# Attention across heads: the rotation on GpSimd alone, sixteen exponentials with the maximum as bias, weights in PSUM, GpSimd's products in four pieces

**Profiler page.** How to read it: one execution, slowest core, us unless ns; L and a number is a source line. 1 busy time by engine, 2 the same in 40 slices (tenths; PEclk the granted TensorE clock), 3 DMA queues, 4 the chain that set the end, 5 groups by cost and what they waited for, 6 DMA issues and landing times.

```text
span 1342.4 us, 29960 instructions
## 1 busy us (share of the span) xinstructions
PE 1079.5 (80%) x9736; PEld 845.4 (63%) x9737; DVE 846.5 (63%) x2025; ACT 598.0 (45%) x1599; POOL 819.1 (61%) x1056
## 2 busy tenths in 40 slices
PE   3889998898899529999947888778778752999992
PEld 1455555554555319999935677667667652999991
DVE  2587888788789313333329999999999951333333
ACT  1377777676777405555522222212212111555551
POOL 6665576865953435555547768687687742555551
PEclk9999999999999759999966877776777785999996
DMA  7000000000000075666610001000000007666666
GB/s 253 26 2 2 10 16 13 18 10 19 18 10 11 27 146 167 189 187 183 182 52 16 17 16 33 5 28 16 2 15 14 5 28 147 179 184 189 185 172 188
DMA packets 97894, 99.95 MB, mean 74 GB/s; under 512 B 13696, under 2 KB 67640, under 8 KB 97798
## 3 DMA queue, kind: packets, MB, share of 16 engines
q1 hardware_dynamic: 80390, 78.05, 21.4%
q0 software_dynamic: 9728, 16.95, 3.8%
q10 hardware_dynamic: 7680, 3.70, 1.5%
HBM read 76.36 MB, written 25.41 MB: 76 GB/s over the span
## 4 chain that ended last, share of the span: by engine, by line
PE 49%; DVE 17%; issue 13%; POOL 11%; ACT 5%; DMA 3%; POOLq 1%; SPq 1%; DVEq 0%; ACTq 0%
PE bank L989 9%; POOL rows_out L779 7%; PE bank L824 6%; PE bank L835 5%; PE bank L1344 5%; PE bank L1383 5%; PE bank L1304 4%; PE bank L1325 2%; PE bank L1299 2%; PE bank L1362 2%; DVE QK L1065 2%; POOL SETTLE L778 1%; DVE VAR L462 1%; DVE PX L1537 1%; DMA PT<-rows_out 1%
## 5 line engine op out<-in xcount | busy, mean ns | idle before, releaser
L800 ACT ACTIVATE QT<-bank,B 128x128 f32<-128x128 f32 x704 | 201.3, 368 | 216.8 <-PE bank L824 216.8
L779 POOL DMA_INDIRECT rows_out<-Y,XI x176 | 175.1, 995 | 91.5 <-POOL SETTLE L778 77.8
L1482 ACT ACTIVATE PT<-bank 128x512 f32<-128x512 f32 x320 | 189.8, 601 | 66.6 <-PE bank L1325 65.8
L824 PE MATMUL bank<-XIT,PT 128*128 128x128 f32 x1408 | 198.6, 285 | 4.3 <-issue 4.3
L835 PE MATMUL bank<-W,QT 128*128 x1408 | 186.3, 275 | 1.2 <-DVE Y L883 1.2
L989 PE MATMUL bank<-PT,IDF 128*128 128x128 f32 x1024 | 180.2, 357 | 4.0 <-DVE PT L1125 4.0
L824 PEld LDWEIGHTS bank<-XIT,PT 128*128 128x128 f32 x1408 | 174.5, 195 | 10.5 <-issue 8.7
L989 PEld LDWEIGHTS bank<-PT,IDF 128*128 128x128 f32 x1024 | 174.5, 270 | 7.9 <-DVE PT L1125 5.9
L835 PEld LDWEIGHTS bank<-W,QT 128*128 128x128 f32 x1408 | 171.3, 192 | 1.6 <-issue 1.6
L878 DVE COPY XIT<-bank 128x128 f32<-128x128 f32 x176 | 51.4, 292 | 172.7 <-PE bank L818 171.8
L936 POOL TENSOR_TENSOR PT<-PT 128x2048 f32<-128x2048 f32 x32 | 154.3, 4822 | 2.5
(11 more groups left out here) (206 smaller groups left out, 2120.1 us busy)
## 6 DMA issues: line engine op xcount, KB each, us to landing
PT<-in_w_dram SPq DMA_DIRECT2D x176, 256.0 KB
XI<-rows_in SPq DMA_DIRECT2D x176, 65.0 KB
W<-in_w2pack_dram SPq DMA_DIRECT2D x4, 1536.0 KB, 13.4
PT<-rows_out SPq DMA_DIRECT2D x24, 256.0 KB, 3.5
rows_out<-Y,XI POOLq DMA_INDIRECT x176
X<-in_h_dram SPq DMA_DIRECT2D x8, 256.0 KB, 5.1
rows_in<-XG,POS POOLq DMA_INDIRECT x128, 2.4
PT<-rows_out ACTq DMA_DIRECT2D x8, 256.0 KB, 6.3
```

The source lines that it names most:

```text
L779: pool.indirect_dma_start(out=rows_out, out_offset=bass.IndirectOffsetOnAxis(ap=XI_I[:, u, D + 1:D + 2], axis=0), in_=Y[:, u % 4, :], in_o ...
L800: a = act.activation(HT[:, u % 2, c, :], psH[u % 2][:, c * P:(c + 1) * P], ACT.Gelu, bias=B1[:, bass.ds(e * FC + c, 1)])
L824: mm = pe.matmul(psH[u % 2][:, c * P:(c + 1) * P], W1[:, u, c * P:(c + 1) * P], XIT[:, u % 2, :], start=True, stop=True)
L1482: act.activation(PT[:, m % PT_SLOTS, :], psB[m % 2][:, :], ACT.Exp, scale=float(D) ** -0.5).then_inc(exp_done, 1)
```

**Timings so far.**

| | before |
|---|---|
| median of 3 runs | 1346.04 us (1344.83 to 1348.08) |
| profiled execution, its time | 1344.54 us |
| its span | 1342.4 us |
| PE busy | 1079.5 us, 80% |
| DVE busy | 846.5 us, 63% |
| ACT busy | 598.0 us, 45% |
| GpSimd (POOL) busy | 819.1 us, 61% |
| mean granted clock of PE | 0.874 |

**Reference program.**

```python
q = (x @ Wq + bq).reshape(B, T, 16, 8)
kv = ((x @ Wdown + bdown) @ Wup + bup).reshape(B, T, 16, 16)
k, v = jnp.split(kv, 2, axis=-1)
q, k = apply_rope(q), apply_rope(k)      # [x1 cos - x2 sin, x1 sin + x2 cos], halves of 4
att = jnp.einsum('bthd,btgd->bthg', q, k) / jnp.sqrt(8.0)
att = jax.nn.softmax(att, axis=-1)       # over the 16 heads g of the same token
out = jnp.einsum('bthg,btgd->bthd', att, v).reshape(B, T, D)
return out @ Wout + bout
```

**Modification.** The cosine product moves from DVE to GpSimd, which then does all four operations of the rotation. GpSimd's product over pairs of heads is four instructions of four query heads each. ATT and ARS get two buffers. DVE takes the negated maximum; its subtraction is gone. ACT takes one exponential per head, with the maximum as bias, and scales the queries by 8 to the power -1/2 when it copies them. EX lies in PSUM, in banks 3 and 6; psF shrinks from two banks to one. PE's slot is reordered: both transposes first, then half of `total`, the output projection, the queries, the other half, the keys. DVE's slot has PROD2 ahead of the reciprocal and BWV, and the addition to X behind them. The diff, cut:

```diff
-        ATT = spent_o[:, 2 * D:4 * D].rearrange("p (h g) -> p h g", h=H)
+        ATT = spent_qk[:, 12 * D:16 * D].rearrange("p (a h g) -> p a h g", a=2, h=H)
+        AMX = sb("AMX", [P, 2, H])
+        ARS = sb("ARS", [P, 2, H])
-        psP, psF, psS = banks[0:2], banks[2:4], banks[4:6]
+        psP, psF, psS = banks[0:2], banks[2], banks[4:6]
+        EX = [banks[i][:, 0:H * H].rearrange("p (h g) -> p h g", h=H) for i in (3, 6)]
@@ attb_pool, rotate and products
-                wait(pool, b_prod, T - 1)
+                wait(pool, b_prod, 4 * (T - 1))
+                pool.tensor_tensor(T1[:, :, :, :], x, table(0, 0, HD), ALU.mult).then_inc(b_rope1, 1)
                 pool.tensor_tensor(T2[:, :, :, 0:half], x[:, :, :, half:HD], table(1, 0, half), ALU.mult).then_inc(b_rope1, 1)
                 pool.tensor_tensor(T2[:, :, :, half:HD], x[:, :, :, 0:half], table(1, half, HD), ALU.mult).then_inc(b_rope1, 1)
-                pool.wait_ge(b_rope1, 2 * (T + 1))
-                pool.wait_ge(b_cos, T + 1)
-                pool.tensor_tensor(r, T1[:, par], T2[:, :, :, :], ALU.add).then_inc(b_rot, 1)
+                pool.wait_ge(b_rope1, 3 * (T + 1))
+                pool.tensor_tensor(r, T1[:, :, :, :], T2[:, :, :, :], ALU.add).then_inc(b_rot, 1)
...
                 wait(pool, b_att, T - 1)
-                pool.tensor_tensor(PROD[:, par], ROT[:, par, 0].unsqueeze(2).broadcast_to([P, H, H, HD]),
-                                   ROT[:, par, 1].unsqueeze(1).broadcast_to([P, H, H, HD]), ALU.mult).then_inc(b_prod, 1)
+                for a in range(0, H, heads):
+                    pool.tensor_tensor(PROD[:, par, a:a + heads], q[:, a:a + heads].unsqueeze(2).broadcast_to([P, heads, H, HD]),
+                                       k.unsqueeze(1).broadcast_to([P, heads, H, HD]), ALU.mult).then_inc(b_prod, 1)
@@ attb_pe
+            def turn_out(T, s):
                 pe.wait_ge(b_wv, T + 1)
-                wait(pe, b_x, T - 1)
+                wait(pe, b_x, T)
+                pe.transpose(psF[:, 0:P], BWV[:, s % 2, :], IDF[:, :]).then_inc(b_wvT, 1)
+            def total(T, s, half):
+
+                if half == 0:
+                    pe.wait_ge(b_p2, T + 1)
+                    wait(pe, b_wv, T - 1)
+                for v in range(half * H // 2, (half + 1) * H // 2):
                     mm = pe.matmul(psS[s % 2][:, 0:D], IDF[:, :], PROD2[:, v, :, :], start=(v == 0), stop=(v == H - 1))
             def slot(T, s, g):
                 if exists(T + 3):
-                    project(T + 3, (s + 3) % RING)
+                    turn_in(T + 3, (s + 3) % RING)
                 if exists(T - 2):
-                    finish(T - 2, (s - 2) % RING)
+                    turn_out(T - 2, (s - 2) % RING)
...
                 if exists(T - 1):
-                    total(T - 1, (s - 1) % RING)
+                    total(T - 1, (s - 1) % RING, 0)
+                if exists(T - 2):
+                    project_out(T - 2, (s - 2) % RING)
+                if exists(T + 3):
+                    queries(T + 3, (s + 3) % RING)
+                if exists(T - 1):
+                    total(T - 1, (s - 1) % RING, 1)
+                if exists(T + 3):
+                    keys(T + 3, (s + 3) % RING)
@@ attb_act: its slot is now exps, turned_in, BWVT copy, latents, route, normalize, copies
-                    act.activation(EX[:, s % 2], SH[:, s % 2], ACT.Exp, scale=float(HD) ** -0.5).then_inc(b_ex, 1)
+            def exps(T, s):
+                act.wait_ge(b_max, T + 1)
+                wait(act, b_red2, T - 1)
+                wait(act, b_p2, T - 1)
+                for h in range(H):
+                    a = act.activation(EX[s % 2][:, h, :], ATT[:, s % 2, h, :], ACT.Exp, bias=AMX[:, s % 2, h:h + 1])
+                a.then_inc(b_ex, 1)
@@ attb_dve, slot (cosines and SH are gone)
+                if exists(T):
+                    dve.wait_ge(b_att, T + 1)
+                    dve.tensor_reduce(AMX[:, s % 2, :], ATT[:, s % 2], AX.X, ALU.max, negate=True).then_inc(b_max, 1)
+                route(2)
+                if exists(T - 1):
+                    dve.wait_ge(b_ex, T)
+                    dve.tensor_reduce(ASUM[:, :], EX[V % 2], AX.X, ALU.add).then_inc(b_red2, 1)
+                    wait(dve, b_sum, T - 1)
+                    dve.tensor_tensor(PROD2[:, :, :, :],
+                                      EX[V % 2].rearrange("p h g -> p g h").unsqueeze(3).broadcast_to([P, H, H, HD]),
+                                      VB[:, V].unsqueeze(2).broadcast_to([P, H, H, HD]), ALU.mult).then_inc(b_p2, 1)
+                    dve.wait_ge(b_red2, T)
+                    wait(dve, b_wv, T - 2)
+                    dve.reciprocal(ARS[:, V % 2, :], ASUM[:, :]).then_inc(b_rs, 1)
+                if exists(T - 2):
+                    dve.wait_ge(b_sum, T - 1)
+                    dve.wait_ge(b_rs, T - 1)
+                    wait(dve, b_wvT, T - 3)
+                    dve.tensor_tensor(BWV[:, s % 2, :].rearrange("p (h d) -> p h d", h=H),
+                                      psS[s % 2][:, 0:D].rearrange("p (h d) -> p h d", h=H),
+                                      ARS[:, s % 2, :].unsqueeze(2).broadcast_to([P, H, HD]), ALU.mult).then_inc(b_wv, 1)
+                route(3)
                 if exists(T - 3):
                     dve.wait_ge(b_o, T - 2)
-                    dve.tensor_tensor(tile_at(X, T - 3), tile_at(X, T - 3), psF[(s - 3) % 2][:, 0:D],
-                                      ALU.add).then_inc(b_x, 1)
+                    dve.tensor_tensor(tile_at(X, T - 3), tile_at(X, T - 3), psF[:, 0:D], ALU.add).then_inc(b_x, 1)
```

More of the change, by code:

```diff
@@ L255, in hybrid_layer @@
         QKR = in_keys[:, 0:4 * D].rearrange("p (a b h d) -> p a b h d", a=2, b=2, h=H)
-        VB = spent_qk[:, 0:8 * D].rearrange("p (a h d) -> p a h d", a=8, h=H)
-        T1 = spent_qk[:, 8 * D:12 * D].rearrange("p (a b h d) -> p a b h d", a=2, b=2, h=H)
+        ROT = in_keys[:, 8 * D:12 * D].rearrange("p (a b h d) -> p a b h d", a=2, b=2, h=H)
+        T1 = spent_qk[:, 8 * D:10 * D].rearrange("p (b h d) -> p b h d", b=2, h=H)
         T2 = spent_o[:, 0:2 * D].rearrange("p (b h d) -> p b h d", b=2, h=H)
-        ROT = in_keys[:, 8 * D:12 * D].rearrange("p (a b h d) -> p a b h d", a=2, b=2, h=H)
+        VB = spent_qk[:, 0:8 * D].rearrange("p (a h d) -> p a h d", a=RING, h=H)
         PROD = weights[:, 8 * FF:16 * FF].rearrange("p (a h g d) -> p a h g d", a=2, h=H, g=H)
-        ATT = spent_o[:, 2 * D:4 * D].rearrange("p (h g) -> p h g", h=H)
-        AMX = sb("AMX", [P, H])
-        SH = in_keys[:, 12 * D:16 * D].rearrange("p (a h g) -> p a h g", a=2, h=H)
-        EX = spent_qk[:, 12 * D:16 * D].rearrange("p (a h g) -> p a h g", a=2, h=H)
+        ATT = spent_qk[:, 12 * D:16 * D].rearrange("p (a h g) -> p a h g", a=2, h=H)
+        AMX = sb("AMX", [P, 2, H])
         PROD2 = weights[:, 16 * FF:20 * FF].rearrange("p (g h d) -> p g h d", g=H, h=H)
         ASUM = sb("ASUM", [P, H])
-        ARS = sb("ARS", [P, H])
+        ARS = sb("ARS", [P, 2, H])
         BWV = spent_o[:, 4 * D:6 * D].rearrange("p (a d) -> p a d", a=2)
@@ L283, in hybrid_layer @@
         b_rope1 = sem("b_rope1")
-        b_cos = sem("b_cos")
         b_rot = sem("b_rot")
@@ L288, in hybrid_layer @@
         b_max = sem("b_max")
-        b_sh = sem("b_sh")
         b_ex = sem("b_ex")
@@ L914, in rotate @@
             def rotate(T, s):
-                par = s % 2
-                x, r = QKR[:, par], ROT[:, par]
+                x, r = QKR[:, s % 2], ROT[:, s % 2]
                 half = HD // 2
@@ L924, in rotate @@
                 wait(pool, b_rot, T)
-                wait(pool, b_prod, T - 1)
+                wait(pool, b_prod, 4 * (T - 1))
+                pool.tensor_tensor(T1[:, :, :, :], x, table(0, 0, HD), ALU.mult).then_inc(b_rope1, 1)
                 pool.tensor_tensor(T2[:, :, :, 0:half], x[:, :, :, half:HD], table(1, 0, half), ALU.mult).then_inc(b_rope1, 1)
                 pool.tensor_tensor(T2[:, :, :, half:HD], x[:, :, :, 0:half], table(1, half, HD), ALU.mult).then_inc(b_rope1, 1)
-                pool.wait_ge(b_rope1, 2 * (T + 1))
-                pool.wait_ge(b_cos, T + 1)
-                pool.tensor_tensor(r, T1[:, par], T2[:, :, :, :], ALU.add).then_inc(b_rot, 1)
+                pool.wait_ge(b_rope1, 3 * (T + 1))
+                pool.tensor_tensor(r, T1[:, :, :, :], T2[:, :, :, :], ALU.add).then_inc(b_rot, 1)
             def products(T, s):
-                par = s % 2
+                par, heads = s % 2, H // 4
+                q, k = (ROT[:, par, i] for i in range(2))
                 pool.wait_ge(b_rot, T + 1)
                 wait(pool, b_att, T - 1)
-                pool.tensor_tensor(PROD[:, par], ROT[:, par, 0].unsqueeze(2).broadcast_to([P, H, H, HD]),
-                                   ROT[:, par, 1].unsqueeze(1).broadcast_to([P, H, H, HD]), ALU.mult).then_inc(b_prod, 1)
+                for a in range(0, H, heads):
```

(91 more changed lines are left out.)

**Estimate beforehand.** DVE, nearly always busy, and in-order PE bound the attention across heads, some 390 of 1342 us; a new DVE-PE ring limits the gain. Saving 0.45 us over 32 tiles, 14 us, it forecast 1332 us, between 1288 and 1366.

**Outcome.** The kernel now needs 2.4% more time.

The changed kernel takes 1374.9 us (median of 10 runs, 1371.86 to 1391.82), the kernel before 1347.14 us beside it. The ratio is 1.0236, 95% interval 1.0194 to 1.0278: slower by 2.4%. The profiled execution took 1388.54 us, span 1386.8 us; of the changed kernel's runs three lie near 1390 us at a mean granted clock of 0.835 to 0.837, the others at 1372 to 1377 us and 0.847 to 0.858, and the profiled one (0.841) belongs with the longer ones: its trace shows a loss of 44 us, the medians differ by 28.

What follows compares the result with a forecast made beforehand.

Steps and rivals of the forecast that it cites:

- the ring: Attention across heads, DVE and PE: product, addition to X, transpose, totals, projection, queries in a closed chain, 12.3 us, about today's tile.
- a better clock: PE in attention across heads: fewer breaks give a somewhat better granted clock and 0.45 us less a tile, 14 us saved.
- DVE loses its cosines, its subtraction and most hold-ups: DVE, attention across heads: cosines 1.44 us, subtraction 0.4 and most hold-ups go; about 11 to 8 us a tile.
- The hold-ups by GpSimd's long product: Small DVE operations held up beside GpSimd's one long product; removing most of this was estimated at 1.6 us a tile.
- PE's waits for ACT are covered: PE's slot in attention across heads: the new order covers its waits for ACT, about 1.2 us a tile.
- The other side: Clock stays, groups' routing on DVE adds to the ring: 12.5 us a tile instead of 12, 1362 us; slower 0.32.

**Why the prediction was wrong.**

The prediction said 1332 us with a range up to 1366; the changed kernel takes 1374.9 us, 2.4% slower than before. The step that failed is the price of the ring. The prediction saw that product, addition to X, transpose, totals, projection and queries would stand in one closed chain, added them up to 12.3 us, found that "about today's tile", and so charged nothing for it; it then took off 0.45 us a tile for a better clock. But today's 12 us were an average that one slot of 20.1 us in four had raised; the undisturbed slots took 9.0 us and became 10.8 us, and the clock of the layer fell from 0.74 to 0.66. A second wait, for the gates' exponential, was not in the prediction at all.

**The main cause.** The change closes a ring between DVE and PE. PE splits its total in two halves and does output projection and queries between them. Its transpose out stands ahead of the total and may start only after DVE's BWV and addition to X, which now stand behind the weighted product PROD2; PROD2 in turn waits for the whole total. An undisturbed tile, one without routing steps on DVE, took 10.8 us in it, 9.0 before. With nothing changed but the two halves of the total put together, so that the 2.1 us of output projection and queries lie beside PROD2, such tiles took 7.2 to 9.0 us and the kernel 1349.94 us, some 25 us less, 0.4% above the kernel before. With the split kept and PROD2 given a second buffer, they took 7.7 to 8.4 us in the later part of the layer and the kernel 1358.35 us, 0.9% above. Two different cuts of the ring both bring most of the loss back.

**The second cause.** ACT computes the exponential of the expert gates, 0.2 us, at the end of its slot, behind the copies of keys and values. Those wait for PE's keys, which the change puts last in PE's slot. DVE now reads the result ahead of the maximum and PROD2, and waited 42.0 us in 5 waits, where it had waited for none before. With the exponential moved up in ACT's order DVE did not wait for it, and twelve tiles in the middle of the layer took 153.7 us instead of 163.6; there the total whole alone had won nothing (163.4 us). By itself the move gave 1368.24 us, which is not clear of the noise (ratio to the kernel before 1.0147, 1.0072 to 1.0223; the changed kernel 1.0194 to 1.0278); with the total whole as well the kernel took 1321.13 us, 1.6% less than the kernel before. So the exponential is worth 7 us with the ring closed and 29 us with it cut, and the cut of the ring 25 us with the late exponential and 47 us without: as long as one of them remains, it takes up much of what the other sets free. The ring is the larger in either order.

Point by point:

- *DVE loses its cosines, its subtraction and most hold-ups, and falls from 11 to 8 us a tile.* Near: in the layer DVE's busy time fell from 372.9 to 295.7 us, by 2.4 us a tile to 9.2. That was real, but in the middle of the layer only the slot with the groups' statistics got shorter by it (20.1 to 15.3 us). Elsewhere DVE's freed time became waiting: 63.9 us for PE before PROD2, 42.0 us for the gates' exponential.
- *The hold-ups by GpSimd's long product are worth 1.6 us a tile, and the pieces remove most.* Right as to the mechanism, too high as to its worth. With both causes mended and the product in one piece again, DVE operations of up to 3.65 us came back and DVE was busy 11 us more in the layer, 0.34 us a tile. The kernel took 1325.87 us instead of 1321.13: ratios to the kernel before of 0.9857 and 0.9842, inside each other's intervals. In a slot where DVE then waits 7.5 us for GpSimd such a hold-up did not show in the slot's length. The pieces also cost GpSimd 0.46 us a tile, which was not separated from their gain. For PROD2 itself the operand in PSUM shows clearly: with both inputs in SBUF it took 2280 to 6189 ns, with one in PSUM 2274 to 2293 ns. This agrees with the Trainium skill, page SBUF — State Buffer, section Who interferes with whom: a DVE instruction with two SBUF inputs contends with a GpSimd instruction that reads SBUF, one with at most one SBUF input, outside the two-port performance modes, does not.
- *PE's waits for ACT are covered.* Right: from 830 to 1070 us PE waited for the addition to X alone. But that single wait is 57.7 us, more than the 48.6 us of all waits for ACT and BWV before.
- *Around the ring 12.3 us, about today's tile.* The ring was found, and compared with the wrong number. Today's tile of 12 us was an average over slots of 9.0, 10.8 and 11.3 us and one of 20.1 us in four, in which routing held DVE up. The ring lengthens the short ones (9.0 to 10.8 us), and long ones stay. The sum of 12.3 was itself too large; the ring ran in 10.8 us, with projection and queries at 1.0 and 1.15 us instead of 1.5 and 1.3. A period of 12.3 us would have looked costly beside 9.0; the wrong comparison outweighed the wrong sum. (The 5.7 us for the totals are half of 32 times the mean of 358 ns, since PE's instructions overlap, 630 of them being busy for 111.3 us; measured they took 3.64 and 2.05 us.)
- *With fewer breaks the clock gets better, 0.45 us a tile.* The breaks did become fewer, 18 in 240 us instead of 63, but together longer (57.7 us instead of 48.6), and the granted clock of the layer went from 0.74 to 0.66. Behind a break of 5.24 us, which followed a slot where DVE came late, the first half of the total took 3.64 us at a granted clock of 0.50, the lower of the two levels, and the second half 2.05 us at 1.00. Behind the 2.08 us breaks of the undisturbed ring the first half still took 3.2 to 3.6 us. With the total whole the layer's clock was 0.76. A low clock in turn lengthens the ring: with the ring closed and only the gates' exponential moved, it stayed at 0.50 for 60 us, at 13.7 us a tile. That the longer breaks are what brings the clock down fits these rows, but no run held one while it changed the other. The Trainium skill, TensorE: Matmul & The Clock Gate, section What's actually happening, says the same of direction: the low level is the default and activity releases it. The trace agrees, by the two halves above, 3.64 us behind the break and 2.05 us after it.
- *The other side: the clock stays, routing comes on top of the ring, 12.5 us a tile, 1362 us.* The right side and the right kind of reason, and too small: between tiles 1 and 31 a tile took 11.8 us before and 13.1 us after. Two things were missing: the clock did not stay, and the order of the gates' exponential on ACT was not followed through the new order of PE's slot. The five slots with that wait took 15.1 to 19.4 us where they had taken 11.3.

What stays open: how the loss divides between ring and clock, as neither could be held while the other was changed; and why some executions of the same kernel get the higher clock.

**What to carry to other kernels.**

When a change moves steps between engines, follow the waits once around and add up what stands serially between two uses of one buffer; compare this sum with the undisturbed period of the loop, not with an average that holds slow iterations. Work put into a gap of an in-order engine helps only if it doesn't also stand between another engine and its next input: here 2.1 us of PE's work a tile, put inside the total instead of behind it, were worth 25 us. And when a producer is moved to the end of its slot, look for small unrelated instructions queued behind its consumer, like the 0.2 us exponential that held DVE for 7.5 us.

**What the runs showed of the hardware.**

A DVE operation with one operand in PSUM runs beside GpSimd at its own speed (PROD2 2.29 us at most in 32, against up to 6.19 us with both in SBUF). Four GpSimd products of 128x512 take 5.1 us together, one of 128x2048, the same work in one instruction, 4.5 us (means over the layer). Sixteen ACT exponentials of 128x16 take 3.25 us together, 0.2 us each from start to start. PE's 16 instructions of half a total took 3.6 to 3.8 us at the lower level of the clock and 2.05 us at the full one, a difference that by itself is about a sixth of a tile's 10.8 us.
